# Slots of their own in HBM for each leaf of the first net, and a table of places for its loads

## Chip, cores and metric

One Trainium2 chip (trn2), one core. The metric is device time of one execution in microseconds (us), the median of the runs; all times below are in us unless marked ns.

## What is computed

Two layers over x of 16 rows x 512 tokens x 256 features, each an attention part and a feed-forward part with a layernorm, shift, scale and gate from a condition vector. Layer 0 has a linear attention and a gated two-matrix block; layer 1 has a chunked delta-rule recurrence over 16 heads, and then three small tree-routed networks ("nets" q, k and v) whose outputs go through a softmax attention. The change touches the nets alone:

```python
def _fff(x, node_w, node_b, w1, b1, w2, b2):
    xf = x.reshape(-1, D)                      # N = 8192 tokens
    cur = zeros(N)
    for _ in range(4):
        score = einsum('nd,nd->n', xf, node_w[cur]) + node_b[cur]
        cur = 2 * cur + 1 + (score >= 0)
    leaf = cur - 15                            # one of 16 leaves for each token
    hidden = relu(xf @ w1[leaf] + b1[leaf])    # 256 -> 64
    return hidden @ w2[leaf] + b2[leaf]        # 64 -> 256
q, k, v = _fff(h, q...), _fff(h, k...), _fff(h, v...)
x = x + gb * (softmax(q @ k.T / 16) @ v)
```

## The kernel before, in words

Five engines run programs written out by hand, tied by semaphores. The stages follow one another:

1. The **first loop** (4 rounds of 4 rows each) does layer 0 and the recurrence of layer 1 and stores its result to HBM (`x3_rows`). ScalarE (ACT) issues the loads and stores of this loop. SyncE (SP) has no part in it: after the weights it writes filler into the slots of the nets, 16 tiles (2 MB) at a time, and waits for each fill before it issues the next (lines 655 to 658). A slot tile is 128 rows of 256 floats. Each of the three nets has 80 slot tiles (64 for the tokens, 16 for the part-filled tiles of 16 leaves), so 5 fills each and 15 in all. SP then waits for the end of the first loop.
2. The **routing loop** (4 rounds of 4 rows; TensorE from line 1807, VectorE from 1430, GpSimd at 813) norms the tokens, finds the leaf of every token for all three nets as a one-hot matrix (`ohb`, 96 rows), turns the tokens into token-major tiles (`h_tok`, line 1075), and counts: a running sum over the tokens (line 1453), masked by GpSimd (line 816), and a matmul per tile give each token its rank within its leaf (`rank_done`, held by ACT at line 1078). A round ends on TensorE with a wait for the last rank (line 1841).
3. The **plan** (VectorE from line 1457): with all counts known, the leaves of a net are laid one behind the other, each rounded up to whole tiles. Slot of a token = 128 x first tile of its leaf + rank - 1 (lines 1492 and 1493). A table of the leaf of each slot tile, four to a word, is made as well (lines 1486 to 1491). `planned` (line 1494) tells everyone.
4. The **scatter and the body**. GpSimd waits for `planned` and scatters the 64 token tiles of net q into its slots, then k's, then v's, by indirect DMAs (lines 821 to 824), one semaphore for each net. SP waits for all 64 of a net (line 688) before it loads that net's tiles, four at a time (512 KB), into a ring of four buffers `xs` (line 685), each as soon as TensorE has turned the four tiles that were there. TensorE turns a tile (line 1860), multiplies it with its leaf's `w1` and `w2` at offsets read from the table of leaves, ACT and VectorE move the parts, ACT stores the output four tiles at a time (line 1108). The body is a loop of 16 tiles a turn, 15 turns, 5 for each net. SP also loads `w2` (2 x 3 MB) for it after the last rank (line 682).
5. The **last loop** gathers the outputs of the nets back into token order and does the softmax attention.

Ahead of TensorE's use, ACT and TensorE read the leaves of a turn from the table into registers (line 1096 on ACT). The order on each engine is that of its program; nothing is reordered.

```python
for net in range(NETS):                    # SyncE, lines 687 to 696
    sp.wait_ge(scattered[net].sem, 16 * TILES)
    if net == 0:
        for a in range(XG):
            load_group(0, 0, a)
```

Of the kernel before, what the change touches and what calls it, by code (L numbers as in the profile page):

```python
# [19 lines left out]
ALU = mybir.AluOpType  # L20
# [39 lines left out]
PACK, BITS = 4, 6  # L60
PACKED = NETS * SLOT_TILES // PACK
LN_EPS, RMS_EPS, NORM_EPS = 1e-5, 1e-6, 1e-6
GATE_MIN = 0.25
# [29 lines left out]

ROUTES = [("net", NETS), ("before", NETS * NETP), ("cuts", TILES), ("one", TILES), ("tiles", SLOT_TILES)]
RCOL, RN = {}, 0
# [57 lines left out]
def build(nc, x_in, w_in, wout_in, wnode_in, w1_in, w2_in, wmod_in, cond_in, scal_in, mats_in, slim_in, tabs_in, route_in, path_in,  # L153
          x2_rows, x3_rows, xin, yout, out):
    with ExitStack() as ctx:
# [143 lines left out]
        start_bf = take_c(2)[0:NR, :].bitcast(BF16)[:, 0:NETS]  # L299
        rank_sum = take_c(TILES * NETS)  # L300
        wide_at = used[0]
        wide = take_c(NS * 3 * K2 * T)
# [261 lines left out]
        rank_held = qk_norm.in_second_loop(NS)  # L564

        filled = ev("slots_filled")
        w_moe = ev("moe_weights_loaded")
# [55 lines left out]
        out_tiles = out.rearrange("(r s) (t p) d -> r s p t d", s=NSC, p=P)  # L623
        xin_groups = [xin[n].rearrange("(n a t p) d -> n a p t d", a=XG, t=GT, p=P) for n in range(NETS)]
        xin_fill = [xin[n].rearrange("(n t p) d -> n p t d", t=BT, p=P) for n in range(NETS)]
        y_groups = [yout[n].rearrange("(n a t p) d -> n a p t d", a=XG, t=GT, p=P) for n in range(NETS)]
# [21 lines left out]
        @block.sync  # L648
        def _(sp):
            for dst, src in loads:  # L650
                sp.dma_start(dst, src).then_inc(loaded.sem, 16)  # L651
            sp.dma_start(w, w_tiles).then_inc(w_loaded.sem, 16)
            sp.wait_ge(loaded.sem, LOADED)
            filler = mats[:, 0:2, :].rearrange("p m n -> p (m n)").unsqueeze(1).broadcast_to([P, BT, D])
            for net in range(NETS):
                for it in range(0, NB):
                    sp.dma_start(xin_fill[net][it], filler).then_inc(filled.sem, 16)
                    sp.wait_ge(filled.sem, it * 16 + 16 * (net * NB + 1))

            for s in range(NS):  # L660
                sp.wait_ge(x_loaded[s].sem, 16 * (ROUNDS + 1))
                sp.wait_ge(x3_stored[s].sem, 16 * ROUNDS)
            def load_row(it, s):
                sp.dma_start(rows_b[s].x.rearrange("p k t -> p (k t)"), x3_tiles[it, s]).then_inc(b_loaded[s].sem, 16)

            for s in range(NS):
                load_row(0, s)
            half = RN // 2
            sp.dma_start(route[0:NR, 0:half], route_in[:, 0:half]).then_inc(c_stored[0].sem, 16)
            sp.dma_start(route[0:NR, half:RN], route_in[:, half:RN]).then_inc(c_stored[1].sem, 16)  # L670
            part = NL // XG
# [12 lines left out]
            def load_group(net, it, a):  # L684
                sp.dma_start(xs[a], xin_groups[net][it, a]).then_inc(xs_loaded[a].sem, 16)

            for net in range(NETS):
                sp.wait_ge(scattered[net].sem, 16 * TILES)
                if net == 0:
                    for a in range(XG):  # L690
                        load_group(0, 0, a)
                before = net * NB - (1 if net else 0)
                for it in range(before, (net + 1) * NB - 1):
                    for a in range(XG):
                        sp.wait_ge(t_turned.sem, t_turned.at(it, a * GT + GT - 1))
                        load_group(net, it + 1 - net * NB, a)

            def load_last(it, s):
                sp.dma_start(rows_c[s].x.rearrange("p k t -> p (k t)"), x3_pairs[it, s]).then_inc(c_loaded[s].sem, 16)

            for s in range(NSC):
                load_last(0, s)
            for it in range(0, ROUNDS_C - 1):
                for s in range(NSC):
                    sp.wait_ge(o_tok.sem, o_tok.at(it, s))
                    load_last(it + 1, s)

        @block.gpsimd
        def _(pool):
# [102 lines left out]

            with pool.Fori(0, ROUNDS) as it:
                for s in range(NS):
                    pool.wait_ge(counted.sem, counted.at(it, s))
                    nc.gpsimd.tensor_tensor(rows_b[s].sel, rows_b[s].count, ohb[:, tokens_of(it, s)], ALU.mult).then_inc(selected.sem, 1)  # L816


            pool.wait_ge(planned.sem, 1)
            pool.wait_ge(filled.sem, 16 * NBODY)  # L820
            for net in range(NETS):
                for t in range(TILES):
# [352 lines left out]
        def _(dve):  # L1175
# [248 lines left out]

            nc.vector.memset(rows_b[NS - 1].count[:, T - 1:T], 0.0).then_inc(plan.sem, 1)
            dve.wait_ge(plan.sem, 1)
            for s in range(NSC):
                dve.wait_ge(c_stored[s].sem, 16)

            with dve.Fori(0, ROUNDS) as it:  # L1430
# [18 lines left out]
                for s in rows:  # L1449
                    dve.wait_ge(leaf_done.sem, leaf_done.at(it, s))  # L1450
                    if s:
                        dve.wait_ge(counted.sem, counted.at(it, s - 1))
                    nc.vector.tensor_tensor_scan(rows_b[s].count, ohb[:, tokens_of(it, s)], sc("zero").broadcast_to([P, T])[0:NR],
                                                 rows_b[(s - 1) % NS].count[:, T - 1:T], ALU.add, ALU.add).then_inc(counted.sem, 1)


            dve.wait_ge(rank_held.sem, rank_held.at(ROUNDS - 1, NS - 1))
            step_no = [1]

            def step(ins):  # L1460
# [5 lines left out]
            begin = leaf_tmp[:, 1:2]  # L1466
            end = leaf_tmp[:, 2:3]
            step(nc.vector.scalar_tensor_tensor(reached[:, 0:TILES], rt("cuts", TILES), rows_b[NS - 1].count[:, T - 1:T], rt("one", TILES), ALU.is_lt, ALU.mult,
                                                accum_out=full))
# [5 lines left out]
            step(nc.vector.tensor_scalar(start_bf, rt("net", NETS), begin, None, ALU.mult))  # L1475
            step(nc.vector.tensor_scalar(reached, rt("tiles", SLOT_TILES), end, None, ALU.is_ge))
            for held in hid:
                step(nc.vector.memset(held[LEAF_W:P, :], 0.0))
                step(nc.vector.memset(held[LEAF_W:LEAF_W + 1, :], 1.0))
# [9 lines left out]
            for a in range(PACK - 3, 0, -1):  # L1489
                step(nc.vector.scalar_tensor_tensor(leaf_sum, leaf_sum, float(1 << BITS), by_place[:, a], ALU.mult, ALU.add))  # L1490
            step(nc.vector.scalar_tensor_tensor(leaves4, leaf_sum, float(1 << BITS), by_place[:, 0], ALU.mult, ALU.add))
            step(nc.vector.scalar_tensor_tensor(rank_sum, ps[:, 7, 0:TILES * NETS], float(P), rank, ALU.mult, ALU.add))
            step(nc.vector.tensor_scalar(slots, rank_sum, -1.0, None, ALU.add))
# [71 lines left out]
        def _(pe):  # L1565
# [241 lines left out]
            with pe.Fori(0, ROUNDS) as it:  # L1807
# [27 lines left out]
                for s in rows:  # L1835
                    pe.wait_ge(tok_held.sem, tok_held.at(it, s))
                    pe.wait_ge(selected.sem, selected.at(it, s))
                    for t in range(TT):
                        last = mm(bank(s, 0)[:, t * NETS:(t + 1) * NETS], rows_b[s].sel[:, t * P:(t + 1) * P], rt("net", NETS))
                    last.then_inc(rank_done.sem, 1)  # L1840
                pe.wait_ge(rank_held.sem, rank_held.at(it, NS - 1))

# [4 lines left out]
            for net in range(NETS):  # L1847
                at = 8 + net * SLOT_TILES
                mm(ps[0:1, 6, at:at + SLOT_TILES], rt("net", NETS)[:, net:net + 1], reached)
            for t in range(TILES):  # L1850
                last = mm(ps[:, 7, t * NETS:(t + 1) * NETS], ohb[:, t * P:(t + 1) * P], start_bf)
# [4 lines left out]
            def turn(it, i):  # L1856
                if i % GT == 0:
                    pe.wait_ge(xs_loaded[i // GT % XG].sem, (it + i // BT) * 16 + 16)
                for k in range(K2):
# [105 lines left out]
def constants():  # L1965
# [15 lines left out]
    for net in range(NETS):  # L1981
        for leaf in range(LEAVES):
            node, n_right = leaf + NODES, 0
            while node:
# [8 lines left out]
              "cuts": np.tile(np.arange(TILES) * P, (len(q), 1)), "one": np.ones((len(q), TILES)),  # L1993
              "tiles": np.tile(np.arange(SLOT_TILES), (len(q), 1))}
    route = np.concatenate([np.asarray(routes[n], np.float32) for n, _ in ROUTES], axis=1)
# [76 lines left out]
```

## Time and profile before

| | us |
|---|---|
| median of 3 runs | 3178.29 (3178.09 to 3180.07) |
| the profiled execution, its own time | 3178.64 |
| its span in the trace | 3176.7 |
| around the span | 1.9 |

| engine | busy us | share of the span |
|---|---|---|
| PE (TensorE matmul) | 2544.9 | 80% |
| PEld (TensorE weight load) | 1837.2 | 58% |
| DVE (VectorE) | 1801.9 | 57% |
| ACT (ScalarE) | 1397.5 | 44% |
| POOL (GpSimd) | 1153.0 | 36% |

In the trace all times count from the start of the span. A stretch is read by its rows: engine, line, what is written from what, how often, and in brackets how long the engine was idle before and what ended that. "SPq", "ACTq" and "POOLq" rows are DMA issues of those engines; the data land later. PEclk is the granted TensorE clock as a share of full speed (1.00 is 2.4 GHz, 0.50 is 1.2 GHz). "DMA" is the mean busy share of the core's 16 DMA engines.

### The profile page before, as it was taken

The numbers are of one execution on the slowest core, as the hardware profiler recorded it, in microseconds if no ns is written. First come the engines' busy times: TensorE is split into PE (matmuls) and PEld (weight loads), VectorE is DVE, ScalarE is ACT, GpSimd is POOL, SyncE is SP. The second block draws the span as 40 slices with busy tenths as digits, with TensorE's granted clock in tenths as the row PEclk, the third lists the DMA queues.
The fourth block names the chain that finished last, engine by engine and source line by source line (L and its number), as shares of the span: only waits on it lengthen the run. The fifth ranks groups of instructions, "written<-read, shape, count | busy, mean of one in ns | idle before, by whom it ended". The sixth has DMA issues, their size and how long they took to land.

```text
span 3176.7 us, 134751 instructions
## 1 busy us (share of the span) xinstructions
PE 2544.9 (80%) x58488; PEld 1837.2 (58%) x58489; DVE 1801.9 (57%) x3888; ACT 1397.5 (44%) x3258; POOL 1153.0 (36%) x1781
## 2 busy tenths in 40 slices
PE   5988669798866879896688889568878249999998
PEld 4544668554456865445586544558745148885554
DVE  2366765436677543667755266685556236664444
ACT  2338345333843534375354436635433124443443
POOL 0244434023252412316242330724201577416662
PEclk9998566799956679995667999666688679999999
DMA  8600000200000020000001000000130369874442
GB/s 303 216 27 1 4 1 0 81 1 27 1 4 1 0 81 1 1 27 3 2 0 53 28 1 27 2 2 1 53 148 27 139 214 331 292 240 139 134 139 90
DMA packets 149076, 225.66 MB, mean 71 GB/s; under 512 B 11824, under 2 KB 124784, under 8 KB 148336
## 3 DMA queue, kind: packets, MB, share of 16 engines
q1 hardware_dynamic: 72816, 96.86, 9.3%
q10 hardware_dynamic: 57600, 75.51, 6.6%
q0 software_dynamic: 18432, 50.36, 4.8%
q8 instruction: 130, 2.13, 0.3%
q14 instruction: 98, 0.80, 0.1%
HBM read 109.44 MB, written 113.25 MB: 70 GB/s over the span
## 4 chain that ended last, share of the span: by engine, by line
PE 65%; DVE 15%; issue 7%; ACT 5%; POOL 5%; DMA 1%; SPq 1%; ACTq 0%; DVEq 0%; POOLq 0%
PE ps L1567 61%; DVE mem L1335 3%; DVE mem L1338 3%; POOL xin_slots_q L823 2%; PE ps L1860 2%; ACT mem L918 1%; POOL mem L758 1%; DVE mem L1345 1%; POOL mem L762 1%; PE ps L1910 1%; DVE mem L1316 1%; DVE mem L1226 1%; DVE mem L1350 1%; POOL mem_c L816 1%; SPq L651 1%
## 5 line engine op out<-in xcount | busy, mean ns | idle before, releaser
L1567 PE MATMUL ps<-mem 32*32 32x32 f32 (+4 forms) x50656 | 1352.2, 234 | 272.1 <-issue 126.5
L1567 PEld LDWEIGHTS ps<-mem 32*32 32x32 f32 (+1 forms) x50656 | 970.4, 143 | 644.1 <-issue 580.7
L1567 PE MATMUL ps<-mem_c 128*128 128x128 f32 (+4 forms) x2152 | 504.8, 374 | 28.6 <-POOL mem_c L816 15.1
L1567 PE MATMUL ps<-mem,mats 128*32 128x128 f32 (+4 forms) x2624 | 365.9, 369 | 145.3 <-DVE mem L1296 46.6
L796 POOL TENSOR_TENSOR mem<-mem,tabs 128x64 f32<-128x64 f32 x1024 | 268.8, 293 | 442.1 <-PE ps L1567 311.3
L1003 ACT ACTIVATE mem<-mem,tabs 128x64 f32<-128x64 f32 x1024 | 290.8, 339 | 314.1 <-PE ps L1567 236.4
L1567 PEld LDWEIGHTS ps<-mem,mats 128*128 128x128 f32 (+2 forms) x2624 | 279.0, 202 | 234.3 <-issue 77.3
L1567 PEld LDWEIGHTS ps<-mem_c 128*128 128x128 f32 (+2 forms) x2152 | 301.7, 193 | 145.1 <-issue 131.7
L1093 ACT ACTIVATE mem_c<-ps,mem_c 64x128 f32<-64x128 f32 x240 | 87.3, 364 | 228.4 <-PE ps L1567 199.5
L758 POOL TENSOR_TENSOR mem<-mem 128x1024 f32<-128x1024 f32 x48 | 111.6, 2365 | 199.2 <-ACT mem L918 199.2
L1860 PE MATMUL ps<-mats,mem_c 128*128 128x128 f32 x480 | 91.7, 274 | 91.0 <-DMA mem_c<-xin_slots_q 90.2
L1278 DVE SCALAR_TENSOR_TENSOR mem<-mem,scal 128x512 f32<-128x512 f32 x192 | 127.6, 746 | 59.2 <-ACT mem L932 59.2
L1504 DVE COPY mem_c<-ps 128x256 f32<-128x256 f32 x240 | 102.2, 426 | 94.1 <-PE ps L1567 94.1
L1498 DVE COPY mem_c<-ps 128x256 f32<-128x256 f32 x240 | 100.0, 417 | 90.5 <-PE ps L1860 90.5
L736 POOL TENSOR_TENSOR mem<-mem,derived 128x512 f32<-128x512 f32 x64 | 87.3, 1400 | 169.7 <-ACT mem L878 169.7
L1860 PEld LDWEIGHTS ps<-mats,mem_c 128*128 128x128 f32 x480 | 67.6, 141 | 115.3 <-issue 91.4
L982 ACT ACTIVATE mem<-ps 128x384 f32<-128x384 f32 x128 | 62.9, 491 | 152.6 <-PE ps L1567 152.5
L1397 DVE TENSOR_TENSOR mem<-mem,ps 128x64 f32<-128x64 f32 x256 | 56.8, 222 | 114.7 <-ACT mem L1009 114.7
L1235 DVE RECIPROCAL mem<-mem 128x256 f32<-128x256 f32 x16 | 26.4, 1710 | 164.5 <-ACT mem L893 164.5
L1381 DVE TENSOR_TENSOR mem<-mem,tabs 128x64 f32<-128x64 f32 x512 | 116.9, 286 | 0.0
L829 POOL DMA_INDIRECT mem_c<-yout_slots_v,mem_c x64 | 60.9, 952 | 141.3 <-DMA yout_slots_v<-mem_c 74.5
L1335 DVE TENSOR_TENSOR mem<-mem 128x60 f32<-128x60 f32 (+7 forms) x240 | 104.6, 436 | 9.4
(164 smaller groups left out, 3435.2 us busy)
## 6 DMA issues: line engine op xcount, KB each, us to landing
x_rows<-mem ACTq DMA_DIRECT2D x32, 512.0 KB, 3.1
mem_c<-x_rows SPq DMA_DIRECT2D x32, 512.0 KB, 4.2
mem<-in_x ACTq DMA_DIRECT2D x20, 512.0 KB, 6.7
xin_slots_q<-mats SPq DMA_DIRECT2D x5, 2048.0 KB, 7.5
xin_slots_k<-mats SPq DMA_DIRECT2D x5, 2048.0 KB, 7.5
xin_slots_v<-mats SPq DMA_DIRECT2D x5, 2048.0 KB, 7.5
mem_c<-xin_slots_q SPq DMA_DIRECT2D x20, 512.0 KB, 5.8
yout_slots_q<-mem_c ACTq DMA_DIRECT2D x20, 512.0 KB, 6.1
```

Of the source, the lines that this page charges most:

```text
L736: last = nc.gpsimd.tensor_tensor(halves(s, dst)[:, k], h[s][:, k, 0:T], keep.broadcast_to([P, T]), ALU.mult)
L758: nc.gpsimd.tensor_tensor(unit(s, VF), unit(s, VF), unit(s, TAP_UNIT[j]), ALU.add).then_inc(v_added.sem, 1)
L796: last = nc.gpsimd.tensor_tensor(slot_of(s, kind), each_head(by_chunk(s, src)[:, :, c], K2), own([P, K2]), ALU.mult)
L1003: last = nc.scalar.activation(slot(q, kind)[:, :, :, hh], chunk_of(q, src, c), ACT.Copy, scale=own_head[:, hh:hh + 1])
L1278: last = nc.vector.scalar_tensor_tensor(halves(s, dst)[:, k], padded_halves(s, u)[:, k, j:j + T], sc("conv", (m * K2 + k) * TAPS + j), hal ...
L1335: nc.vector.tensor_tensor(tmp, colj, rowj, ALU.mult).then_inc(solve_mul.sem, 1)
L1338: nc.vector.tensor_tensor(left, left, tmp, ALU.subtract).then_inc(solve_sub.sem, 1)
L1381: last = nc.vector.tensor_tensor(slot_of(s, "products"), each_head(by_chunk(s, QMASK)[:, :, c], K2), own_upto.unsqueeze(1).broadcast_to([P ...
L1498: nc.vector.tensor_copy(ht[i % 4], turn_slot(i)).then_inc(t_held.sem, 1)
L1504: nc.vector.tensor_copy(ys[i // GT][:, i % GT, :], ps[:, 6 + i % 2, 0:D]).then_inc(y_held.sem, 1)
L1567: return nc.tensor.matmul(dst, lhsT, rhs, start=start, stop=stop)
L1860: last = nc.tensor.transpose(turn_slot(i)[:, k * P:(k + 1) * P], xs[i // GT % XG][:, i % GT, k * P:(k + 1) * P], mat("ident"))
```

## The change

Net q no longer waits for the plan to place its tokens. Each of its 16 leaves has 64 tiles (8192 slots) of its own in HBM, so a token's slot is 8192 x leaf + rank - 1, known at the end of its routing round. Four more matmuls a row give 8192 x leaf for each token, one more VectorE operation a row adds rank and base, and GpSimd scatters the row's four tiles within the routing loop, which is now written out four times. The slots of q are 1024 tiles (134 MB) in place of 80, all filled in advance: 64 fills of 2 MB for q in place of 5 (the 10 of k and v stay). The plan makes one more table, the place of each of the 80 tiles that hold tokens, and SP reads four places into registers for every group of four tiles and loads each tile by a DMA of its own. Tiles of k and v are loaded one by one as well, at fixed places. k and v are scattered as before, after `planned`. In the diff below a line of "..." stands for what is left out.

```diff
+OWN_BLOCKS = LEAVES * TILES
+FILL_OWN = OWN_BLOCKS // BT
+OWN_AT, BLOCK_AT = 16, 256
...
@@ SyncE
             for net in range(NETS):
-                for it in range(0, NB):
+                before, n = (FILL_OWN + (net - 1) * NB, NB) if net else (0, FILL_OWN)
+                for it in range(0, n):
                     sp.dma_start(xin_fill[net][it], filler).then_inc(filled.sem, 16)
-                    sp.wait_ge(filled.sem, it * 16 + 16 * (net * NB + 1))
+                    sp.wait_ge(filled.sem, it * 16 + 16 * (before + 1))
...
             def load_group(net, it, a):
-                sp.dma_start(xs[a], xin_groups[net][it, a]).then_inc(xs_loaded[a].sem, 16)
-
-            for net in range(NETS):
+                for t in range(GT):
+                    sp.dma_start(xs[a][:, t, :], xin_groups[net][it, a][:, t, :]).then_inc(xs_loaded[a].sem, 16)
+
+            def load_own_group(it, a):
+                where = nc.values_load_multi_w_load_instructions(blocks[:, bass.ds(it * BT + a * GT, GT)], engines=[mybir.EngineType.SP], min_val=0,
+                                                                 max_val=OWN_BLOCKS - 1, skip_runtime_bounds_check_because=CLAMPED)[1]
+                for t in range(GT):
+                    sp.dma_start(xs[a][:, t, :], own_blocks[where[t]]).then_inc(xs_loaded[a].sem, 16)
+
+            sp.wait_ge(planned.sem, 1)
+            sp.wait_ge(scattered[0].sem, 16 * TILES)
+            for a in range(XG):
+                load_own_group(0, a)
+            with sp.Fori(0, NB - 1) as it:
+                for a in range(XG):
+                    sp.wait_ge(t_turned.sem, t_turned.at(it, a * GT + GT - 1))
+                    load_own_group(it + 1, a)
+
+            for net in range(1, NETS):
                 sp.wait_ge(scattered[net].sem, 16 * TILES)
...
@@ GpSimd
-            with pool.Fori(0, ROUNDS) as it:
+            pool.wait_ge(filled.sem, 16 * (FILL_OWN + (NETS - 1) * NB))
+            for it in range(ROUNDS):
                 for s in range(NS):
                     pool.wait_ge(counted.sem, counted.at(it, s))
                     nc.gpsimd.tensor_tensor(rows_b[s].sel, rows_b[s].count, ohb[:, tokens_of(it, s)], ALU.mult).then_inc(selected.sem, 1)
+                for s in range(NS):
+                    pool.wait_ge(tok_held.sem, tok_held.at(it, s))
+                    pool.wait_ge(own_slot_done.sem, own_slot_done.at(it, s))
+                    for t in range((it * NS + s) * TT, (it * NS + s + 1) * TT):
+                        nc.gpsimd.indirect_dma_start(out=xin[0][:, :], out_offset=bass.IndirectOffsetOnAxis(ap=own_slots[:, t:t + 1], axis=0),
+                                                     in_=h_tok[:, t, :], in_offset=None).then_inc(scattered[0].sem, 16)
 
             pool.wait_ge(planned.sem, 1)
-            pool.wait_ge(filled.sem, 16 * NBODY)
-            for net in range(NETS):
+            for net in range(1, NETS):
...
@@ VectorE
-            nc.vector.memset(rows_b[NS - 1].count[:, T - 1:T], 0.0).then_inc(plan.sem, 1)
-            dve.wait_ge(plan.sem, 1)
             for s in range(NSC):
                 dve.wait_ge(c_stored[s].sem, 16)
+            nc.vector.tensor_copy(own_base, rt("own_base", 1)).then_inc(plan.sem, 1)
+            dve.wait_ge(plan.sem, 1)
+            nc.vector.memset(rows_b[NS - 1].count[:, T - 1:T], 0.0).then_inc(plan.sem, 1)
+            dve.wait_ge(plan.sem, 2)
...
+                for s in rows:
+                    dve.wait_ge(rank_held.sem, rank_held.at(it, s))
+                    row = (it * NS + s) * TT
+                    own_rank = rank[:, bass.ds(row * NETS, TT * NETS)].rearrange("p (t n) -> p t n", n=NETS)[:, :, 0]
+                    nc.vector.scalar_tensor_tensor(own_slots[:, bass.ds(row, TT)], own_rank, -1.0, bank(s, 0)[:, OWN_AT:OWN_AT + TT],
+                                                   ALU.add, ALU.add).then_inc(own_slot_done.sem, 1)
...
+            step(nc.vector.scalar_tensor_tensor(free, full, float(-TILES), rt("own_net", 1), ALU.add, ALU.mult))
...
+            step(nc.vector.tensor_tensor(block_f, ps[0:1, 6, BLOCK_AT:BLOCK_AT + SLOT_TILES], rt("tiles", SLOT_TILES)[0:1], ALU.add))
+            step(nc.vector.tensor_scalar(blocks, block_f, OWN_BLOCKS - 1.0, None, ALU.min))
...
@@ TensorE
                     pe.wait_ge(tok_held.sem, tok_held.at(it, s))
                     pe.wait_ge(selected.sem, selected.at(it, s))
                     for t in range(TT):
+                        mm(bank(s, 0)[:, OWN_AT + t:OWN_AT + t + 1], ohb[:, bass.ds((it * NS + s) * T + t * P, P)], own_base)
+                    for t in range(TT):
                         last = mm(bank(s, 0)[:, t * NETS:(t + 1) * NETS], rows_b[s].sel[:, t * P:(t + 1) * P], rt("net", NETS))
                     last.then_inc(rank_done.sem, 1)
-                pe.wait_ge(rank_held.sem, rank_held.at(it, NS - 1))
+                pe.wait_ge(own_slot_done.sem, own_slot_done.at(it, NS - 1))
...
+            mm(ps[0:1, 6, BLOCK_AT:BLOCK_AT + SLOT_TILES], leaf_tmp[:, 3:4], reached)
...
                 if i % GT == 0:
-                    pe.wait_ge(xs_loaded[i // GT % XG].sem, (it + i // BT) * 16 + 16)
+                    pe.wait_ge(xs_loaded[i // GT % XG].sem, (it + i // BT) * (16 * GT) + 16 * GT)
```

## Rows read from the trace of the kernel before

**Rows 1.** Stages from the last routing round on: us, busy (x) by engine, PEclk, DMA, GB/s

```profile
2444.00:2484.30 40.30, 32.89 (x196) 21.06 (x196) 24.70 (x24) 15.61 (x24) 7.33 (x4) 0.88 0.00 1
2484.30:2494.70 10.40, 3.24 (x72) 2.77 (x72) 5.08 (x29) 0.00 (x0) 0.00 (x0) 0.50 0.93 373
2494.70:2582.20 87.50, 0.03 (x1) 0.06 (x1) 0.00 (x0) 1.09 (x4) 66.74 (x69) 0.50 0.38 136
2582.20:2862.00 279.80, 269.77 (x1921) 241.61 (x1921) 182.87 (x480) 134.63 (x476) 134.70 (x140) 0.99 0.86 291
```

**Rows 2.** Instructions that write or read the slots of q; durations in ns

```profile
L823 POOL DMA_INDIRECT xin_slots_q<-mem_c x64: 965/969/1172, 2494.7 to 2575.2; - x64
...
DMA to landing us min/median/max: 2.4/2.4/11.9
```

**Rows 3.** Timeline, last routing round and the plan: start, length in us

```profile
2474.05 7.33 POOL L816 TENSOR_TENSOR mem_c<-mem_c 96x512 f32<-96x512 f32 x4 [33.62 <-DVE mem_c L1453]
...
2484.09 0.18 ACT L1078 ACTIVATE mem_c<-ps 128x12 f32 x1 [1.53 <-PE ps L1567]
2484.30 0.81 SPq L682 DMA_DIRECT2D mem_c<-in_w  x2
...
2490.11 1.78 PEld L1567 LDWEIGHTS ps<-mem_c 96*128 96x128 bf16 x64 [0.27 <-issue]
...
2494.38 0.06 DVE L1494 MEMSET mem_c<- 96x1 f32 x1
```

**Rows 4.** Timeline, last scatter of q and start of the body

```profile
2575.17 0.97 POOL L823 DMA_INDIRECT xin_slots_q<-mem_c  x1 [0.30 <-issue]
...
2577.58 22.05 SPq L685 DMA_DIRECT2D mem_c<-xin_slots_q  x8
...
2582.17 1.94 PE L1860 MATMUL ps<-mats,mem_c 128*128 128x128 f32 x8 [90.19 <-DMA mem_c<-xin_slots_q]
```

**Rows 5.** Timeline of ACT in the body, around the start of a turn

```profile
2601.30 0.36 ACT L1093 ACTIVATE mem_c<-ps,mem_c 64x128 f32<-64x128 f32 x1 [1.01 <-PE ps L1567]
...
2605.15 0.38 ACTq L1108 DMA_DIRECT2D yout_slots_q<-mem_c  x1
2606.50 0.36 ACT L1093 ACTIVATE mem_c<-ps,mem_c 64x128 f32<-64x128 f32 x1 [1.81 <-issue]
```

**Rows 6.** Waits of SP: engine, line, releaser, us in total, times, longest

```profile
SPq L685 <- PE ps L1860: 222.7, 53, 6.0
...
SPq L685 <- DMA xin_slots_k<-mem_c: 3.0, 1, 3.0
```

**Rows 7.** Timeline of SP in the first loop: the fills of q, k and v

```profile
22.69 35.44 SPq L657 DMA_DIRECT2D xin_slots_q<-mats  x5
65.28 30.93 SPq L657 DMA_DIRECT2D xin_slots_k<-mats  x5
103.54 32.07 SPq L657 DMA_DIRECT2D xin_slots_v<-mats  x5
```

**Rows 8.** The same stretch of rounds 0 and 1 of the first loop, columns of rows 1

```profile
69.80:213.70 143.90, 130.29 (x560) 67.84 (x560) 72.78 (x77) 48.62 (x69) 53.70 (x32) 0.95 0.41 138
639.70:783.70 144.00, 130.34 (x561) 67.88 (x561) 72.85 (x77) 48.62 (x69) 53.70 (x32) 0.95 0.00 1
```

**Rows 9.** DMA queues from 70 to 140 us: packets, MB, share of 16 engines

```profile
q1 hardware_dynamic: 18585, 18.88, 80.3%
q8 instruction: 3, 0.05, 0.3%
```

**Rows 10.** Timeline of PE in the products stage of round 0

```profile
352.82 2.77 PE L1567 MATMUL ps<-mem 32*32 32x48 f32 x125 [1.05 <-issue]
```

**Rows 11.** Waits of PE from 330 to 425 us

```profile
PE ps L1567 <- issue: 16.6, 15, 1.9
```

**Rows 12.** DMA queues from 340 to 370 us

```profile
q8 instruction: 8, 0.13, 2.0%
```

**Rows 13.** Chain that ended last, end of round 0: start, length, what

```profile
616.33 5.70 DMA x_rows<-mem
```

More of the change, by code:

```diff
@@ L91 @@
     TN += _n
-ROUTES = [("net", NETS), ("before", NETS * NETP), ("cuts", TILES), ("one", TILES), ("tiles", SLOT_TILES)]
+ROUTES = [("net", NETS), ("before", NETS * NETP), ("cuts", TILES), ("one", TILES), ("tiles", SLOT_TILES),
+          ("own_base", 1), ("own_net", 1)]
 RCOL, RN = {}, 0
@@ L300, in build @@
         rank_sum = take_c(TILES * NETS)
+        own_slots = take_c(TILES).bitcast(I32)
+        own_base = take_c(1)[0:NR, :].bitcast(BF16)[:, 0:1]
+        block_f = take_c(SLOT_TILES)[0:1, :]
+        blocks = take_c(SLOT_TILES)[0:1, :].bitcast(I32)
         wide_at = used[0]
@@ L564, in build @@
         rank_held = qk_norm.in_second_loop(NS)
+        own_slot_done = qk_rnorm.in_second_loop(NS)
         filled = ev("slots_filled")
@@ L624, in build @@
         xin_groups = [xin[n].rearrange("(n a t p) d -> n a p t d", a=XG, t=GT, p=P) for n in range(NETS)]
+        own_blocks = xin[0].rearrange("(b p) d -> b p d", p=P)
         xin_fill = [xin[n].rearrange("(n t p) d -> n p t d", t=BT, p=P) for n in range(NETS)]
@@ L684, in load_group @@
             def load_group(net, it, a):
-                sp.dma_start(xs[a], xin_groups[net][it, a]).then_inc(xs_loaded[a].sem, 16)
-            for net in range(NETS):
+                for t in range(GT):
[14 more added lines that the diff above has]
+            for net in range(1, NETS):
                 sp.wait_ge(scattered[net].sem, 16 * TILES)
[L689 to L692, printed above, removed]
+                before = net * NB - 1
                 for it in range(before, (net + 1) * NB - 1):
@@ L1454, in _ @@
                                                  rows_b[(s - 1) % NS].count[:, T - 1:T], ALU.add, ALU.add).then_inc(counted.sem, 1)
+                for s in rows:
[4 more added lines that the diff above has]
+                                                   ALU.add, ALU.add).then_inc(own_slot_done.sem, 1)
             dve.wait_ge(rank_held.sem, rank_held.at(ROUNDS - 1, NS - 1))
-            step_no = [1]
+            step_no = [2]
             def step(ins):
@@ L1467, in _ @@
             end = leaf_tmp[:, 2:3]
+            free = leaf_tmp[:, 3:4]
             step(nc.vector.scalar_tensor_tensor(reached[:, 0:TILES], rt("cuts", TILES), rows_b[NS - 1].count[:, T - 1:T], rt("one", TILES), ALU.is_lt, ALU.mult,
@@ L1993, in constants @@
               "cuts": np.tile(np.arange(TILES) * P, (len(q), 1)), "one": np.ones((len(q), TILES)),
-              "tiles": np.tile(np.arange(SLOT_TILES), (len(q), 1))}
+              "tiles": np.tile(np.arange(SLOT_TILES), (len(q), 1)),
+              "own_base": np.where(q < LEAVES, q * TILES * P, 0)[:, None], "own_net": np.where(q < LEAVES, -1.0, 0.0)[:, None]}
     route = np.concatenate([np.asarray(routes[n], np.float32) for n, _ in ROUTES], axis=1)
@@ L2066 @@
     for name in ("xin", "yout"):
-        args.append([nc.dram_tensor(f"{name}_slots_{n}", (SLOT_TILES * P, D), F32, kind="Internal").ap() for n in nets])
+        tiles = [OWN_BLOCKS if name == "xin" and n == "q" else SLOT_TILES for n in nets]
+        args.append([nc.dram_tensor(f"{name}_slots_{n}", (k * P, D), F32, kind="Internal").ap() for n, k in zip(nets, tiles)])
     args.append(nc.dram_tensor("out_x", (B, T, D), F32, kind="ExternalOutput").ap())
```

## The prediction, made before the changed kernel ran

> **What bounds the kernel now.** I first read the stages by time, then the slots of q, then the timeline at both ends of the gap they show. From 2494.7 to 2582.2 us TensorE, VectorE and ACT do next to nothing while GpSimd is busy for 66.7 of 87.5 us [rows 1]: it scatters net q, 64 times, 965 to 1172 ns each [rows 2]. The first of them starts at 2494.7 [rows 2], behind the plan's last instruction at 2494.38 [rows 3], the last at 2575.17; SP's first load follows at 2577.58, when that one has landed (2.4 us [rows 2]), and TensorE starts at 2582.17, having waited 90.19 us for it [rows 4]. So the cadence is (2575.2 - 2494.7) / 63 = 1.278 us a scatter [rows 2]. This stage is bound by GpSimd's issue, with the DMA engines at 0.38. The stages around it are bound elsewhere: a routing round (40.3 us) uses GpSimd for 7.33 us, the body (279.8 us) has TensorE busy for 269.8 [rows 1]. The scatters of k and v lie beside the body, and the change leaves them there.
>
> **The start of the body moves.** I follow the new chain on the clock of before. GpSimd's last four masks end at 2474.05 + 7.33 = 2481.4 [rows 3]. What comes ahead of them grows a little. Each round gets 16 bf16 matmuls like the plan's 64 in 1.78 us (28 ns each) [rows 3], 0.45 us, of which I count 0.25, since in the first two rows TensorE waits for GpSimd; and a round now ends after one more small operation on VectorE, for which the nearest row is ACT's 0.18 us on 12 columns [rows 3] with its hand-over of some 0.15. That makes 0.6 a round (bounds 0.3 and 1.2); the copy of the base ahead of the loop and its wait are as small, 0.5. So the last masks end 0.5 + 3 x 0.6 = 2.3 later, at 2483.7. The scatters of rounds 0 to 2 lie beside the next round: masks and 16 scatters take 7.33 + 16 x 1.278 = 27.8 of 40.3 us on GpSimd, and nobody else stands behind them; without that cover each would cost 20.4. The last round's 16 show: the last is issued at 2483.7 + 0.3 + 15 x 1.278 = 2503.2 and lands at 2505.6. The plan, 2.9 later by the rounds and the copy and with three more steps of some 0.3, ends near 2498 and is no longer last.
>
> Then SP. From its first load to TensorE's first turn took 4.6 us [rows 4]. It now reads four registers first. No row shows that on SP; ACT does it at the start of a turn, where its idle time after a store is 1.81 against 1.01 us [rows 5], so 0.8 for four with the loop's branch. Bounds are 0 and 3.2, if one alone cost as much; I take 0.8, the same kind of load on an engine of the same kind. Four issues of 0.38 [rows 5] in place of one add 1.1. That gives 2505.6 + 4.6 + 1.9 = 2512.1. `w2` comes at the same time: 6.3 MB at 373 GB/s [rows 1] take 16.9 us from about 2487, and the 2.1 MB of scatters beside it another 5.6, so it ends by 2510; for loads slowed by it I add 0.9. **TensorE starts at 2513.0 in place of 2582.2: 69 us less** (bounds 63 and 72).
>
> A page's price for the register load is higher. The Trainium skill, DMA: Bandwidth & Descriptors, section Latency and other measured facts, has a floor of some 600 ns for one such load; if four stood in line that would be 2.4 us in place of 0.8, and the sum 1.6 longer by this estimate.
>
> **The body stays as long as it is.** A group of four tiles takes 279.8 / 60 = 4.66 us [rows 1]. SP spends 0.8 on registers, 4 x 0.38 on issues and, I guess from these, 0.5 on addresses: 2.8. Before, it waited 222.7 us for TensorE in 53 waits, 4.2 us each [rows 6], so it has room, and a buffer is needed again only 12 tiles (14 us) after it came free. k's scatters start right behind q's last and take 64 x 1.278 = 82 us, as before, so SP's wait of 3.0 us for k [rows 6] recurs, and the ring covers it again. The bytes are the same, with the DMA engines at 0.86 in this stage [rows 1]; three more completions a group I cost at nothing (bounds 0 and 5: room for a tenth more work in the loads, and no stall shown). The last loop is untouched.
>
> **The fills.** 59 are added, one after the other, (103.54 - 65.28) / 5 = 7.65 us each. The first five end at 65.28, then 69 follow: to 593 us, or some 620 with the three 2 MB transfers of ACT in that time [rows 7]. SP has nothing else to do until 2314, and GpSimd asks for them only in the routing loop, so no wait is longer. What they meet is everything else that moves in round 0. Computing does not feel them: the stretch from 69.8 to 213.7, half of it under fills (DMA 0.41), took 143.9 us, and 144.0 one round later without [rows 8]. But the code is moved by the same engines. In the products stage (326 to 390 us) TensorE runs 125 or 126 matmuls and as many weight loads in 2.77 us and then stands idle for about 1.05 [rows 10], 15 times, 16.6 us in all, for nothing the profile shows [rows 11]; in that stage 8 instruction packets of 16 KB pass in 30 us, one for each such block [rows 12]. I read this as TensorE waiting for its next packet of code. After the change round 0 has this stage under fills, with the engines 80% busy. A code packet takes 0.003 x 16 x 70 / 3 = 1.1 us there and 0.02 x 16 x 30 / 8 = 1.2 us without [rows 9, 12], so only its turn can come later. Bounds: 0, or a whole fill, 7.65. A packet of the fill takes 0.803 x 16 x 70 / 18585 = 48 ns [rows 9]; standing behind a dozen of them is 0.55 us, which I take, as it is nearest to the unchanged 1.1. **16 blocks make 9 us more.** At the end of round 0 a store of 5.70 us is on the chain at 616 [rows 13], which the last fills may stretch: 3 us (0 to 6).
>
> A rule of the Trainium skill speaks against the change here. The same page of it, DMA: Bandwidth & Descriptors, section Queues, rings and completion order, says that an engine drains a whole packet of one ring, typically 9 to 17 descriptors and at most 64, before it turns to the next. At 48 ns each this estimate gives 0.4 to 0.8 us a block, and 3.1 at the ceiling: the 9 us would be 7 to 13, or 49. No row here shows how many are drained at a time.
>
> **Sum.** -69 + 9 + 3 = -57 on the profiled execution's 3178.64 (span 3176.7 and 1.9 around it); its time is 0.35 above the median, so I say **3121**. A measurement of this kernel tells 0.2%, about 6 us, from no change.
>
> **Rivals.**
> 1. *Code stands behind whole fills.* Place: the products stage of round 0; price up to 16 x 7.65 = 122 us, 3178.6 - 69 + 122 + 3 = 3235, **slower**. It decides from 66 / 16 = 4.1 us a block. For it: the engines are at 80%, and 600 us of fills cover the stage. Against it: a code packet takes as long under fills [rows 9, 12], and the stretch that had three of them under fills lost nothing [rows 8], though there TensorE needs code far less often. Chance 0.07.
> 2. *SP becomes the bound of q's body.* If each register load costs 0.8 alone, a group takes 3.2 + 1.5 + 0.5 = 5.2 us against 4.66: 20 groups add 11, the first load 2.4: 3134. At 1.2 each it is 6.8: 43 and 4 more, 3168. For it: no row shows such a load on SP. Against it: ACT's four in 0.8 [rows 5], SP's 4.2 us of waiting a group [rows 6]. The 0.6 of the Trainium skill's page named above would give 2.4 + 2.0 = 4.4 by that estimate, just within. Chance 0.10.
> 3. *The move does not hide.* Indirect DMAs within the routing loop cost twice as much: GpSimd needs 7.3 + 40.9 = 48.2 us a round, 8 more than a round, three times, and the last 16 take 20 more: 3121 + 44 = 3165. Against it: beside the busy VectorE of the body GpSimd is busy for 134.7 us with 140 operations, 0.96 each, no more than q's 0.969 [rows 1, 2]. Chance 0.05.
>
> **How the numbers follow.** The forecast as worked out, between 3105 (no cost of fills, all of the gain) and 3140, has 0.78; its own bounds and rival 2's first price make the range 3105 to 3142, which leaves out 0.17: rival 1, rival 3, and rival 2's second price. Slower by over 0.2% takes most of rival 1: 0.06. Within 0.2%: 0.02. Faster: 0.92.
>
> **What would show it.** Right: q's first load near 2506 plus what round 0 lost; TensorE's wait for it near 20 us; body within 2 us of 279.8; round 0 of the first loop about 12 us longer than before and rounds 1 to 3 not; PE's idle time for "issue" from 330 to 400 us near 25 in place of 16.6. Wrong: rounds of the routing loop over 42 us, SP no longer waiting for TensorE in q's turns, or TensorE waiting for loads within the body. If the fills cost nothing, the time is near 3110.

## The result, and the profile after

After: 3159.19 us, the median of 6 runs (3146.84 to 3168.98), against 3180.02 (3178.09 to 3192.88) for the kernel before beside it. The ratio is 0.9925, interval 0.9901 to 0.9949: faster, by 0.7% or some 21 us, where 57 were forecast. The profiled execution took 3168.72, 9.5 above its median, with a span of 3166.9: 9.8 us less than before. Where they come from and go, by the same marks in both traces:

| stretch | before | after | difference |
|---|---|---|---|
| start to TensorE's first products of round 1 (first loop) | 627.53 | 648.70 | +21.2 |
| from there to SP's first load of the routing loop | 1690.21 | 1701.14 | +10.9 |
| from there to TensorE's first turn in the body | 264.43 | 196.46 | -68.0 |
| the body, to the last loop | 279.79 | 306.14 | +26.3 |
| the last loop | 314.75 | 314.46 | -0.3 |

**The start of the body** went as forecast. The slots of q in the changed kernel (columns as in [rows 2]): the scatters now spread from 2391.9 to 2535.1.

```profile
L704 SPq DMA_DIRECT2D mem_c<-xin_slots_q x80: 332/333/1261, 2542.4 to 2631.9; - x80
L669 SPq DMA_DIRECT2D xin_slots_q<-mats x64: 372/372/388, 22.5 to 549.4; - x64
L847 POOL DMA_INDIRECT xin_slots_q<-mem_c x64: 968/972/1177, 2391.9 to 2535.1; - x64
...
DMA to landing us min/median/max: 7.5/8.0/13.4
```

Its timeline at the end of the plan answers to [rows 4]. The plan ends at 2530.1, the last scatter is issued at 2535.07, SP's loads start at 2542.35, and TensorE has waited 19.15 us in place of 90.19.

```profile
2535.07 0.97 POOL L847 DMA_INDIRECT xin_slots_q<-mem_c  x1 [0.31 <-issue]
2536.35 0.97 POOL L853 DMA_INDIRECT xin_slots_k<-mem_c  x1 [0.30 <-issue]
...
2542.35 7.08 SPq L704 DMA_DIRECT2D mem_c<-xin_slots_q  x12
...
2546.30 1.94 PE L1905 MATMUL ps<-mats,mem_c 128*128 128x128 f32 x8 [19.15 <-DMA mem_c<-xin_slots_q]
```

**The body** did not stay as long as it was. The stages, columns as in [rows 1]: 306.14 us in place of 279.80 for the same 480 copies of VectorE. The DMA engines are less busy (0.80 in place of 0.86), so the bytes don't bound it.

```profile
2516.00:2536.30 20.30, 5.76 (x86) 5.10 (x86) 5.98 (x34) 1.46 (x6) 15.46 (x16) 0.50 0.88 347
2546.30:2852.44 306.14, 277.11 (x1920) 245.25 (x1920) 183.46 (x480) 133.85 (x476) 131.89 (x136) 0.98 0.80 265
```

What TensorE waits for in that stretch (the first row is the 19 us ahead of it) is ACT: L1118 copies a leaf's `w1` at the offsets that ACT has just read into registers. Before, no such wait stood in the body.

```profile
PE ps L1905 <- DMA mem_c<-xin_slots_q: 19.3, 2, 19.2
PE ps L1609 <- ACT mem_c L1118: 17.7, 13, 2.0
PE ps L1609 <- issue: 8.5, 14, 1.1
PE ps L1609 <- ACT mem_c L1123: 1.4, 1, 1.4
```

The line in question is ACT's read of the four words of a turn (min, median and max in ns; of the 16 reads the first takes one word and the last three). It is L1127 after, and took 2.28 us:

```profile
L1127 ACTq TENSOR_LOAD <-mem_c x16: 474/2282/3172, 2530.2 to 2835.6; - x16
```

The same instruction was L1097 before, and took 0.45:

```profile
L1097 ACTq TENSOR_LOAD <-mem_c x16: 308/449/943, 2494.6 to 2845.0; - x16
```

In the chain that ended last (the work that led to the last instruction, followed back from it), from 2540 to 2860 us, this line has 10.3%, where it had 0.2% in the like stretch before (2576 to 2870), and it stands there in 14 turns; two of them, each with the TensorE piece behind it (start, length):

```profile
2636.37 2.77 ACTq L1127
2639.93 1.15 PE ps L1609 x6
...
2656.69 2.50 ACTq L1127
```

**Round 0 of the first loop** lost more than forecast. TensorE's timeline in the products stage (from 328 us; before, every gap was like the one in [rows 10]):

```profile
334.29 2.78 PE L1609 MATMUL ps<-mem 32*32 32x48 f32 x126 [0.94 <-issue]
341.43 2.77 PE L1609 MATMUL ps<-mem 32*32 32x48 f32 x125 [4.37 <-issue]
345.30 2.77 PE L1609 MATMUL ps<-mem 32*32 32x48 f32 x126 [1.09 <-issue]
351.35 2.78 PE L1609 MATMUL ps<-mem 32*32 32x48 f32 x126 [3.28 <-issue]
358.41 2.77 PE L1609 MATMUL ps<-mem 32*32 32x48 f32 x125 [4.29 <-issue]
362.49 2.78 PE L1609 MATMUL ps<-mem 32*32 32x48 f32 x126 [1.31 <-issue]
...
441.32 2.11 PE L1609 MATMUL ps<-mem 32*32 32x16 f32 x192 [2.55 <-DVE mem L1393]
```

About two gaps in three have grown from some 1.05 to between 2.9 and 4.6 us. TensorE's waits from 325 to 435 us add them up:

```profile
PE ps L1609 <- issue: 45.6, 16, 4.6
```

The 16 gaps of before come to 17.9 us: the 16.6 of [rows 11] and one that its view puts down to ACT (first line). TensorE also waited for VectorE there, at the end of the stage (second line). Of this 2.55 us are left, in the last line of the timeline above:

```profile
PE ps L1567 <- ACT mem L982: 1.3, 1, 1.3
PE ps L1567 <- DVE mem L1363: 18.8, 1, 18.8
```

That TensorE waits for code there can be dated in both traces, by the half us in which an instruction packet passes on queue q8. Before, packets passed from 342.5, 346.0, 350.0 and 354.0, each while a block still ran, and the next block began 2.4 to 3.0 us later (344.91, 348.99, 352.82, 356.68). After, the packets ahead of long gaps passed only when the block was over: from 339.0 (the block ended at 337.1), 349.0 (348.1), 355.5 (354.1) and 366.5 (365.3), and the next block again began 2.3 to 2.9 us later (341.43, 351.35, 358.41, 368.79).

### The profile page after: what moved, and what is told of

Same layout as the page of the kernel before. It is cut to its first block, busy times and chain, and to the rows that moved or that the text cites. A ratio compares the mean times of both kernels' runs of the same rounds, so it can differ in the third digit from the quotient of the medians.

```text
span 3166.9 us, 135438 instructions
## 1 busy us (share of the span) xinstructions
PE 2568.3 (81%) x58554; PEld 1849.1 (58%) x58555; DVE 1803.4 (57%) x3908; ACT 1398.0 (44%) x3258; POOL 1146.2 (36%) x1781
## 4 chain that ended last, share of the span: by engine, by line
PE 67%; DVE 16%; issue 8%; ACT 4%; ACTq 2%; POOL 2%; DMA 1%; SPq 1%; DVEq 0%; POOLq 0%
PE ps L1609 63%; DVE mem L1365 3%; DVE mem L1368 3%; PE ps L1905 1%; ACTq L1127 1%; PE ps L1955 1%; DVE mem L1375 1%; DVE mem L1323 1%; DVE mem_c L1485 1%; DVE mem L1346 1%; DVE mem L1256 1%; DVE mem L1316 1%; PE ps L1674 1%; POOL mem L783 1%; SPq L662 1%
## 5 line engine op out<-in xcount | busy, mean ns | idle before, releaser
L1609 PE MATMUL ps<-mem_c 128*128 128x128 f32 (+5 forms) x2218 | 517.0, 371 | 43.3 <-ACT mem_c L1118 17.7
L1609 PE MATMUL ps<-mem,mats 128*32 128x128 f32 (+4 forms) x2624 | 375.6, 372 | 149.4 <-DVE mem L1326 44.3
L1609 PEld LDWEIGHTS ps<-mem_c 128*128 128x128 f32 (+3 forms) x2218 | 310.0, 192 | 164.7 <-issue 136.4
L1265 DVE RECIPROCAL mem<-mem 128x256 f32<-128x256 f32 x16 | 26.3, 1709 | 164.8 <-ACT mem L923 164.8
L1365 DVE TENSOR_TENSOR mem<-mem 128x60 f32<-128x60 f32 (+7 forms) x240 | 104.0, 433 | 9.4
L1368 DVE TENSOR_TENSOR mem<-mem 128x60 f32<-128x60 f32 (+7 forms) x240 | 99.9, 416 | 8.3
```

Of the source, the lines that this page charges most:

```text
L1365: nc.vector.tensor_tensor(tmp, colj, rowj, ALU.mult).then_inc(solve_mul.sem, 1)
L1368: nc.vector.tensor_tensor(left, left, tmp, ALU.subtract).then_inc(solve_sub.sem, 1)
L1609: return nc.tensor.matmul(dst, lhsT, rhs, start=start, stop=stop)
```

## The experiments

**Theory A**: the change makes the route table two columns wider, which moves `leaves4`, the table of leaves, by 8 bytes in SBUF; a read of four words into registers is fast where it begins on a multiple of 16 bytes and slow elsewhere. Counted from the start of the large tile that holds it (`mem_c`), `leaves4` began at word 27711 before, and ACT reads from word 1, 5, 9, ... of it: 27712 is a multiple of four words. After, ACT's first word is 27714. The rival B: the reads are slow because 128 KB loads, four times as many, stand beside them. Apart from that, the fills are the cost of round 0 (theory F), or they are not.

**Two pads of 8 bytes in the changed kernel** (one puts `leaves4` back on its old remainder of 16 bytes, at word 27715, the other keeps SP's table `blocks` on a multiple of 16 bytes).

```diff
         route = take_c(RN)
+        take_c(2)
...
+        take_c(2)
         block_f = ...
```

> The changed kernel with two unused words after the route table and two ahead of the table of places, so that the table of leaves and the table of places begin on the same remainder of 16 bytes for ACT's and SP's four-word register loads (0). Theory A (ACT's register load is slow since the two columns added to the route table moved the table of leaves by 8 bytes, so that its four words no longer begin on a multiple of 16 bytes): ACT's register load falls from 2.28 to about 0.45 us in the middle, TensorE's first turn of the body to the first of the last loop takes about 280 us, the whole about 26 us less than the changed kernel, near 3135 to 3143. Rival B (the loads of one tile each, four times as many DMAs from SP, hold it up) and rival C (SP's own register loads hold it up): it stays near 2.3 us and the time does not move.

3141.89 (3138.78 to 3145.22), ratio 0.9877 (0.9854 to 0.9901), 17 below the changed kernel's median, with only the addresses behind the pads changed. The read is fast again:

```profile
L1129 ACTq TENSOR_LOAD <-mem_c x16: 314/494/829, 2525.3 to 2807.2; - x16
```

The body takes 282.6 us (2541.32 to 2823.94), 23.5 less than 306.1, and TensorE's wait for ACT's copy of `w1` is gone. So A holds, in sign and near the size expected, with 128 KB loads left as they are.

**One pad of 8 bytes in the kernel before.**

```diff
         route = take_c(RN)
+        take_c(2)
```

> The kernel before with two unused words after the route table and nothing else. Theory A: ACT's register load rises from 0.45 to about 2.3 us, the body from 280 to about 305 us, the whole by about 25 us to 3205. Rivals B and C: nothing moves, since neither the loads nor SP are touched.

3199.63 (3186.81 to 3208.19), ratio 1.0056 (1.0039 to 1.0074). Eight bytes alone make the old kernel some 18 us slower, a little less than expected; the body takes 295.3 us (2586.96 to 2882.22) against 279.8, where 305 were expected.

```profile
L1098 ACTq TENSOR_LOAD <-mem_c x16: 477/1742/2592, 2499.7 to 2865.3; - x16
```

**64 fills in the kernel before**, written over and over into q's 80 tiles, and nothing else of the change.

```diff
-                for it in range(0, NB):
-                    sp.dma_start(xin_fill[net][it], filler)...
+                before, n = (64 + (net - 1) * NB, NB) if net else (0, 64)
+                for it in range(0, n):
+                    sp.dma_start(xin_fill[net][it % NB], filler)...
...
```

> The kernel before with 64 fills of q in place of 5, into the same five places again and again; nothing else. Theory (the fills hold up code packets of TensorE in the products stage of round 0 and the transfers at its end): round 0 of the first loop about 23 us longer, TensorE's idle time there for nothing shown near 45 us in place of 16.6, rounds 1 to 3 as before, the whole about 3201. Rival (the 23 us come from elsewhere in the changed kernel): round 0 within 5 us of before.

3201.45 (3194.66 to 3207.04), ratio 1.0069 (1.0045 to 1.0093): the fills alone cost some 21 us. In the trace round 1's first products come at 644.78, 17.3 later than before; the body is 279.5. TensorE's waits from 325 to 435 us:

```profile
PE ps L1568 <- issue: 42.1, 15, 4.4
```

**The padded kernel with paced fills**: 19 at the start of each of the four rounds, still one at a time, so that they end with the round's first part.

```diff
...
+            fills = [(net, it) for net in range(NETS) for it in range(NB if net else FILL_OWN)]
+            a_round = -(-len(fills) // ROUNDS)
+            for n, (net, it) in enumerate(fills):
+                if n % a_round == 0:
+                    sp.wait_ge(x_turned.sem, x_turned.at(n // a_round, NS - 1))
+                sp.dma_start(xin_fill[net][it], filler).then_inc(filled.sem, 16)
+                sp.wait_ge(filled.sem, 16 * (n + 1))
```

> The changed kernel with the words of the first experiment, and its 74 fills put off: 19 at the start of each round of the first loop (17 in the last), which ends them some 150 us into a round, ahead of the products stage. Theory: idle time of TensorE for nothing shown in the products stage of round 0 back near 17 us, each round a few us longer than before at most, the whole some 15 to 20 us below the first experiment, near 3115 to 3120. Rival (fills cost wherever they stand, in proportion to their number): the 23 us are spread over four rounds and the time is that of the first experiment.

3117.45 (3109.78 to 3123.38), ratio 0.98 (0.9777 to 0.9823): 24 below the padded kernel. The same bytes, moved to where TensorE runs long matmuls from little code (3 instruction packets in 70 us [rows 9], against 8 in 30 in the products stage [rows 12]), cost nothing that the runs show. The waits of that stretch are those of before, the one for VectorE too:

```profile
PE ps L1613 <- DVE mem L1397: 21.7, 1, 21.7
PE ps L1613 <- issue: 14.4, 16, 2.1
```

**The changed kernel with k and v loaded four tiles at a time**, which takes away 120 of the 180 loads that the change had added; `leaves4` stays displaced.

```diff
-                for t in range(GT):
-                    sp.dma_start(xs[a][:, t, :], xin_groups[net][it, a][:, t, :]).then_inc(xs_loaded[a].sem, 16)
+                sp.dma_start(xs[a], xin_groups[net][it, a]).then_inc(xs_loaded[a].sem, 16 * GT)
```

> The changed kernel with the tiles of k and v loaded four at a time again (one DMA of 512 KB in place of four); the tables stand where the change put them. Theory A (place of the table): ACT's register load stays near 2.3 us in all turns, k's and v's too. Rival B (many small loads): it falls to about 0.45 us in the turns of k and v, and the body is about 15 us shorter.

3155.39 once (3175.8 for the kernel before on that chip). The reads stay slow and the body long (299.9 us), so rival B is out as the cause. But the small loads have a share in the price of a displaced read. In the last third of the body (five reads, net v) its median is 1.32 us here and 1.29 in the kernel before with one pad, both with 512 KB loads, and 2.06 in the changed kernel; the body is 295.3 us with no small loads, 299.9 with those of q alone and 306.1 with all. With the table in its place all of them cost 2.8 at most (282.6). Each of these is one profiled execution.

```profile
L1126 ACTq TENSOR_LOAD <-mem_c x16: 473/2020/2891, 2523.0 to 2822.1; - x16
```

**The padded kernel without its second pad**, so that SP's table (`blocks`, now at word 28202), and not ACT's, begins 8 bytes past a multiple of 16.

```diff
-        take_c(2)
         block_f = ...
```

> The first experiment without the second pair of words: the table of leaves stands right for ACT, the table of places begins 8 bytes past a multiple of 16. Theory A for any engine: ACT's register load near 0.45 us, SP's rises from 0.44 to 2 us or more; SP has 4.2 us of waiting a group, so the time is within 5 us of the first experiment. Rival (the rule holds for ACT's position in its program, not for an address): SP's stays at 0.44 us.

3137.24 once. SP's reads of four words go from 0.45 us to 1.52 (the second row is the padded kernel's own, in the fence below it), and the body stays at 282.1: SP has the room that the prediction gave it.

```profile
L702 SPq TENSOR_LOAD <-mem_c x20: 902/1518/2626, 2532.1 to 2617.0; - x20
```

```profile
L703 SPq TENSOR_LOAD <-mem_c x20: 298/450/922, 2536.1 to 2615.4; - x20
```

**The paced kernel with a table of TensorE's own.** TensorE reads words 0, 4, 8, ... of `leaves4`, which has not begun on a multiple of 16 bytes in any kernel so far, the one before among them (word 27711, 27713 or 27715: 12, 4 or 12 bytes past one). The pads had moved all that lies behind them by 8 bytes; here that is moved by 60 words, a multiple of 16 bytes, so that TensorE's table alone changes its remainder. One more VectorE step in the plan writes the table a second time, at such a place.

```diff
+        leaves_pe = take_c(PACKED)[0:1, :].bitcast(I32)
...
+            step(nc.vector.scalar_tensor_tensor(leaves_pe, leaf_sum, float(1 << BITS), by_place[:, 0], ALU.mult, ALU.add))
...
-                return ...(leaves4[:, bass.ds(at, n)], engines=[mybir.EngineType.PE], ...
+                return ...(leaves_pe[:, bass.ds(at, n)], engines=[mybir.EngineType.PE], ...
```

> The fourth experiment with a second copy of the table of leaves that begins on a multiple of 16 bytes, read by TensorE (its four words begin one word ahead of ACT's, so one table can't suit both); one more VectorE step in the plan. Theory A for any engine: TensorE's register load falls from 1.47 to about 0.45 us; the gap at the start of a turn shrinks by some 0.5 us, the body by 5 to 13 us, the whole to 3105 to 3112. Rival (TensorE's load takes its time whatever the address): 1.4 us stays and the time is that of the fourth experiment.

The read in the paced kernel, and here:

```profile
L1927 PEldq TENSOR_LOAD <-mem_c x15: 1000/1470/1989, 2516.9 to 2776.7; - x15
L1929 PEldq TENSOR_LOAD <-mem_c x15: 329/475/965, 2529.0 to 2782.6; - x15
```

The median of that read falls from 1.47 us to 0.48. TensorE's waits in the body without a releaser, 9.4 us over 14 turns in the paced kernel, are 0.7 here, and the body takes 275.8 us against 282.4. The time does not tell it: 3115.16 (3104.86 to 3117.81), ratio 0.9776 (0.9753 to 0.9799), above the 3105 to 3112 expected and 2 us below the paced kernel, with overlapping intervals. Both versions are some 63 to 69 us faster than the kernel before and, by medians, some 42 to 44 faster than the changed one.

**Size of the pieces of a fill.** Is it the number of DMA packets ahead of a code packet that counts? The kernel with 64 fills, with pieces of 2 KB and of 512 B in place of 1 KB:

```diff
...
-            filler = mats[:, 0:2, :].rearrange("p m n -> p (m n)").unsqueeze(1).broadcast_to([P, BT, D])
+            filler = mats[:, 0:4, :].rearrange("p m n -> p (m n)").unsqueeze(1).broadcast_to([P, BT // 2, 2 * D])
```

> The third experiment (the kernel before with 64 fills of q) with fills of the same 2 MB written in pieces of 2 KB in place of 1 KB. If a code packet waits for a number of pieces to pass, TensorE's longest idle times in the products stage rise from 4.4 to about 7 us and their sum from 42 to 60 or more; if it waits for a number of bytes or for a share of the engine, both stay as in the third experiment (sum 38 to 46).

```diff
+            filler = mats[:, 0, :].unsqueeze(1).broadcast_to([P, BT, D // 2])
...
+                    for a in range(2):
+                        sp.dma_start(xin_fill[net][it % NB][:, :, a * (D // 2):(a + 1) * (D // 2)], filler).then_inc(filled.sem, 16)
...
```

> The third experiment with the fills written in pieces of 512 bytes, two DMAs of 1 MB for each 2 MB. If a code packet waits for a number of pieces, the longest idle times in the products stage fall to about 3 us; if for a number of bytes, they stay near 4.4.

3194.69 and 3188.23, once each. TensorE's waits from 325 to 435 us, for 2 KB and then for 512 B:

```profile
PE ps L1568 <- issue: 43.1, 16, 4.4
```

```profile
PE ps L1569 <- issue: 37.7, 18, 4.2
```

The DMA queue from 70 to 140 us, in the same order:

```profile
q1 hardware_dynamic: 9637, 19.41, 77.2%
```

```profile
q1 hardware_dynamic: 31601, 16.05, 78.2%
```

A packet takes 0.772 x 16 x 70 / 9637 = 90 ns, and 0.782 x 16 x 70 / 31601 = 28 ns; it was 48 [rows 9]. The longest gap between blocks is 4.4 us for 2 KB and 3.8 for 512 B (the 4.2 lies behind the products stage), against 4.4 and 4.6 for 1 KB. From 1 to 2 KB the wait does not follow the packet's length. With 512 B it is shorter: most of the long gaps are 3.0 to 3.3 us, the 16 gaps of the stage come to 33.3 us in place of 43.4 (1 KB) and 43.1 (2 KB), and round 1 starts 6.7 us later than before (634.26) in place of 17.3 (1 KB) and 14.4 (2 KB, 641.91). Neither a number of pieces nor a number of bytes fits both steps.

## Why the prediction was right in direction and wrong in size

**The step that failed: "The body stays as long as it is".** It was costed at 0 (bounds 0 and 5 for the completions) and measured +26.3. Its working looked at loads, waits and bytes, and there it was right: with the pads the body is 282.6, 2.8 longer and within the bounds. What it left out was that two columns more in the route table move whatever is allocated behind them. The diff shows the columns (`own_base`, `own_net`), and the offsets can be worked out from the code. But the price of a register read, 0.8 us for four words with the loop's branch [rows 5], was taken as a property of the instruction, and it belongs to its address too: 0.45 us as the table lay, 2.28 displaced. ACT makes that read at the start of each of 15 turns, ahead of the copy of `w1` for which TensorE waits; 14 of them came onto the chain, at some 1.8 us more each: 25 us by this estimate. TensorE's own rows split it otherwise: its waits in the body, the first aside, rose from 9.9 to 28.3 us, and its busy time from 269.8 to 277.1, at a granted clock of 0.98 in place of 0.99; with the pads it is 270.9 again. The two pads show the cause both ways, and the reads of SP and TensorE depend on the 16 bytes as well. The term left out a second thing: without the small loads a displaced table costs the body 15.5 us (the kernel before with one pad), and not 26.

**The fills: the right place, a term too small.** 9 + 3 us were forecast. The fills alone cost 17 us in the trace and 21 by medians; pacing them gave back 24. The mechanism was the one named, code that comes late in the products stage of round 0: the packets pass late, the gaps are the same 16, and they shrink back when the fills are elsewhere. Two numbers were off and partly cancelled. TensorE's idle time grew by 45.6 - 17.9 = 27.7 us, 1.7 a block in place of 0.55. And 18.8 - 2.55 = 16.3 of these cost nothing, since TensorE had to wait for VectorE behind that stage anyway: cover that the prediction did not look for. The stage, from 325.25 to 424.59 before (first block to the end of the products), takes 328.62 to 441.32 after: 13.4 more. That is the 11.4 that stayed and 1.9 in its first three long blocks, which took 6.4 us before and 8.3 after (granted clock 0.76 from 328 to 341 us before, 0.50 from 331 to 348 after). Another 3.4 had come ahead of that stage, and 4.4 came behind it by the start of round 1, where the fills of v still run. That the total of round 0, 21, lies nearer to the 12 than 27.7 does is luck: the cover was not forecast.

The price was taken from the row nearest to "unchanged", a code packet's own time [rows 9, 12]. That says nothing about its turn. The rule weighed against it, in the Trainium skill, DMA: Bandwidth & Descriptors, section Queues, rings and completion order (an engine empties one ring's packet, up to 64 descriptors, before it turns to the next ring), gave 7 to 13 us or, at the ceiling, 49 by estimate. The 27.7 lie between. With one descriptor taken for each piece of a fill, the ceiling's 3.1 us at 1 KB beside the longest gap's growth of 4.6 - 1.05 = 3.5 would nearly do; by the same working, an estimate, 512 B pieces would give 1.8 and 2 KB pieces 64 x 90 ns = 5.7, and the gaps grew by at most 2.8 and 3.4. So from 1 to 2 KB the wait did not scale as a count of descriptors would. How a code packet gets its turn stays open; that the fills delay it is shown by adding them alone, by moving them and by the times at which the packets pass.

**The start of the body: right in its sum**, -68.0 against -69. GpSimd's last mask ended 165.85 us after SP's first load, 2.2 later than before, where 2.3 was counted; the last scatter was issued 185.2 us after SP's first load, within 0.3 of the forecast (2503.2 - 2317.7). Two of its terms missed and offset each other: the last scatter took 6.4 us to SP's next step in place of 2.4, behind the load of `w2` and the scatters ahead of it with the DMA engines at 0.88; and from there to TensorE's start it took 4.8 in place of 7.4 (4.6 + 1.9 + 0.9). SP's read with its branch cost the 0.9 us (2541.46 to 2542.35) that 0.8 was counted for; but the last 128 KB of the group landed 2.23 us after its issue, where the 512 KB load of before took 4.45, and the 0.9 set aside for loads slowed by `w2` was not needed. For the register read, the Trainium skill, DMA: Bandwidth & Descriptors, section Latency and other measured facts, has a floor of some 600 ns; the aligned medians here, 0.36 to 0.51 us for four words, lie below it and the displaced ones, 1.1 to 2.3, well above.

**The rivals.** SP did not become the bound: it still waits for TensorE in q's turns, and even with its reads at 1.52 us the body stays as long. The move does hide. Of the 66 us in the products stage from which the first rival decides, the fills reached 27.7.

**What is not settled.** Rounds 1 to 3 of the first loop took 10.9 us longer in the profiled execution of after, where no instruction differs. The last fill, counted to end near 620, still moves until 653.5, 5 us into that stretch, and round 1's first products took 10.30 us in place of 8.65. The same stretch (1690.21 before) took 1697.66 in the padded kernel (2344.85 - 647.19), 1688.54 in the one with fills alone (2333.32 - 644.78) and 1697.66 in the kernel before with one pad (2323.46 - 625.80), which has no more fills than before. I take most of it as spread between executions; what sets it was not tried. Without it the sum closes on the medians, -68 + 21 + 26 = -21, though its terms come from one execution each.

## What to carry to other kernels

When a change adds a column to a table, work out where everything allocated behind it now lies, and whether a read into registers at the head of a loop still begins on a multiple of 16 bytes. Before costing idle DMA time as free, look for the stage that runs the most instructions per us: here its code came through the same engines, and the background traffic cost nothing once it stood in stages of long instructions. And where a delay is added ahead of a wait for another engine, subtract that wait first.

## What the runs showed of the hardware that was not expected

- A read of four words from SBUF into registers took a median of 0.36 to 0.51 us when it began on a multiple of 16 bytes, on ACT, SP and TensorE alike; begun 4 or 12 bytes past one it took 1.1 to 1.5 us on TensorE, and 8 bytes past one 1.5 on SP and 1.7 to 2.3 on ACT, the longer the more 128 KB loads stood beside it.
- With a 2 MB fill under way, TensorE's pauses between blocks of some 126 matmuls and as many weight loads grew from 1.05 us to as much as 4.6, 4.4 and 3.8 with pieces of 1 KB, 2 KB and 512 B; a block began some 2.3 to 3.3 us after a packet of code passed, with fills and without.
- An indirect DMA of 128 rows that landed in 2.4 us on quiet queues took 6.3 at the end of the load of `w2`; from 2535 to 2543 us the scatters' queue moved 1.81 MB, where 7 scatters of 128 KB were issued, so earlier ones were still in it.
